# Compressed interaction network: four more product pairs split into high and low halves, nine subtracted by GpSimd and three by VectorE from PSUM

**Trace summary.** The page is one execution under the profiler, slowest core; times in us unless marked ns, Lnnn a source line. Parts: engine busy times, 40 slices in busy tenths (PEclk is TensorE's granted clock), DMA queues, the critical chain, the costliest instruction groups (busy, mean ns, idle before and its releaser), DMA issues.

```text
span 1060.0 us, 10775 instructions
## 1 busy us (share of the span) xinstructions
PE 970.8 (92%) x3176; PEld 591.6 (56%) x3176; DVE 841.8 (79%) x705; ACT 400.3 (38%) x522; POOL 795.2 (75%) x454
## 2 busy tenths in 40 slices
PE   0026999999999999999999999999999999999999
PEld 0013666665666655566666655566666666666644
DVE  2105888889888888889888888889888879888873
ACT  0313443443434443443434343343434443434322
POOL 6737888988778888988778888988766666666650
PEclk9998999999999999999999999999999999999999
DMA  6122222221222222221222222221122222222000
GB/s 158 36 69 69 68 67 67 68 49 34 57 61 67 67 67 67 67 54 33 52 62 67 67 67 67 67 54 37 47 59 63 63 63 63 63 63 57 6 0 0
DMA packets 44693, 61.31 MB, mean 58 GB/s; under 512 B 9413, under 2 KB 18101, under 8 KB 44678
## 3 DMA queue, kind: packets, MB, share of 16 engines
q1 hardware_dynamic: 34754, 56.29, 20.6%
q0 software_dynamic: 6144, 3.16, 2.3%
q10 hardware_dynamic: 3780, 1.70, 0.7%
HBM read 57.96 MB, written 3.15 MB: 58 GB/s over the span
## 4 chain that ended last, share of the span: by engine, by line
PE 72%; POOL 18%; issue 3%; DVE 3%; ACT 2%; DMA 1%; DVEq 0%; SPq 0%; POOLq 0%
PE acc L474 39%; POOL prod_lo L380 11%; PE acc L488 9%; PE acc L482 8%; PE acc L480 8%; POOL rows L359 7%; PE right L457 4%; DVE prod L618 2%; ACT prod_hi L741 2%; PE stage L429 1%; PE stage L436 1%; PE stage L443 1%; DMA left<-x_dram 1%; DVE ys L591 1%; PE right L530 0%
## 5 line engine op out<-in xcount | busy, mean ns | idle before, releaser
L380 POOL TENSOR_TENSOR prod_lo<-prod,prod_hi 128x1024 fp32r<-128x1024 f32 x256 | 611.1, 2390 | 197.7 <-ACT prod_hi L741 195.1
L618 DVE TENSOR_TENSOR prod<-right,left 128x1024 f32<-128x1024 f32 x512 | 607.8, 1219 | 112.0 <-PE right L457 35.9
L474 PE MATMUL acc<-prod,w_full 128*128 128x512 f32 x1152 | 539.2, 595 | 0.9 <-DVE prod L618 0.9
L741 ACT CAST prod_hi<-prod 128x1024 fp32r<-128x1024 f32 x256 | 268.2, 1048 | 393.1 <-DVE prod L618 345.0
L474 PEld LDWEIGHTS acc<-prod,w_full 128*128 128x128 f32 x1152 | 216.7, 190 | 175.2 <-issue 155.2
L480 PE MATMUL acc<-prod_hi,w_hi 128*128 128x512 f32 x512 | 253.8, 496 | 9.4 <-ACT prod_hi L741 9.4
L359 POOL DMA_INDIRECT rows<-in_tbl,idx x192 | 183.4, 955 | 41.0 <-issue 38.6
L482 PE MATMUL acc<-prod_hi,w_lo 128*128 128x512 f32 x512 | 202.2, 395 | 0.0
L488 PE MATMUL acc<-prod_lo,w_hi 128*128 128x512 f32 x512 | 163.7, 401 | 7.0 <-POOL prod_lo L380 5.9
L480 PEld LDWEIGHTS acc<-prod_hi,w_hi 128*128 128x128 f32 x512 | 97.0, 189 | 70.2 <-issue 43.0
L482 PEld LDWEIGHTS acc<-prod_hi,w_lo 128*128 128x128 f32 x512 | 96.7, 189 | 47.6 <-issue 30.6
(11 more groups left out here) (53 smaller groups left out, 310.2 us busy)
## 6 DMA issues: line engine op xcount, KB each, us to landing
left<-x_dram SPq DMA_DIRECT2D x192, 256.0 KB
rows<-in_tbl,idx POOLq DMA_INDIRECT x192, 2.4
x_dram<-x_full SPq DMA_DIRECT2D x32, 96.0 KB, 1.9
left<-in_L_rec_W ACTq DMA_DIRECT2D x24, 64.0 KB
prod<-in_L_rec_W SPq DMA_DIRECT2D x18, 64.0 KB
sums<-in_picks SPq DMA_DIRECT2D x1, 512.0 KB, 3.8
top<-in_W_top SPq DMA_DIRECT2D x1, 512.0 KB
top<-in_W_top SPq DMA_DIRECT2D x1, 256.0 KB
```

Source lines behind the costliest of these rows:

```text
L380: nc.gpsimd.tensor_tensor(prod_lo[:, SLOT[j]], prod[:, SLOT[j]], prod_hi[:, SLOT[j]].bitcast(F32), ALU.subtract) \
L474: last = nc.tensor.matmul(acc, w_full[:, n, e, :], prod[:, slot, e, :], start=(first and e == 0), stop=(final and e == 1))
L618: nc.vector.tensor_tensor(prod[:, SLOT[j]], r, two, ALU.mult).then_inc(multiplied, 1)
L741: nc.scalar.copy(prod_hi[:, SLOT[j]], prod[:, SLOT[j]]).then_inc(hi_ready, 1)
```

**Old kernel.**

| what | value |
|---|---|
| time, median of 3 runs | 1063.04 us (1062.27 to 1065.13) |
| the profiled execution: its time, its span | 1062.01 us, 1060.0 us |
| TensorE (PE) busy | 970.8 us, 92% |
| VectorE (DVE) busy | 841.8 us, 79% |
| ScalarE (ACT) busy | 400.3 us, 38% |
| GpSimd (POOL) busy | 795.2 us, 75% |
| chain that ended last | PE 72%, POOL 18%, issue 3%, DVE 3%, ACT 2%, DMA 1% |

**Task.**

```python
e = jnp.stack([tbl_0[ids[:, 0]], ..., tbl_47[ids[:, 47]]], axis=1)      # (512, 48, 32)
x0 = jnp.transpose(e, (0, 2, 1)); xk = x0; results = []
for i, (W, b) in enumerate(((W0, b0), (W1, b1))):
    cross = jnp.einsum('bkf,bkg->bkfg', x0, xk).reshape(512, 32, F * fv)
    z = jax.nn.relu(jnp.einsum('bkc,cd->bkd', cross, W) + b)
    if i != 1:
        xk, direct = jnp.split(z, 2, axis=2)
    else:
        direct = z
    results.append(direct)
z = jnp.concatenate(results, axis=2).sum(axis=1)                         # (512, 192)
h = jnp.concatenate([z, dense_ctx], axis=1)
h = jnp.maximum(h @ W_top1 + b_top1, 0.0)
h = jnp.maximum(h @ W_top2 + b_top2, 0.0)
y = h @ W_top3
```

**Modification.**

- Twelve of 17 pairs are split. Nine (P) have their low half subtracted by GpSimd as before. Three (D) are multiplied into a new pair of PSUM banks (`pprod`), cast from there by ScalarE, and subtracted by VectorE from PSUM. Five pairs (N) stay plain.
- The low half of a split pair is contracted two pairs later than its high half. A slot of the products is free once its low half is subtracted; high and low halves have a ring of their own.
- The rows of the tables are transposed in plain fp32 out of the gathered rows, and x is split after that, out of PSUM; before, the rows were split first and joined after. The "mix" left operand comes from DRAM with the other left operands; it was a matmul and a copy.
- The low half of y is subtracted from PSUM (`acc0`, rectified in place), not from a copy in SBUF. The copies of y and z are stored with k innermost, so the sums over k read neighbouring values.
- Eight gathers in each of six steps of a block of eight, in place of seven in each step; all loops are unrolled; the weights come laid out in the order of use.

```diff
-KIND = "PNPNPNPNPNNNPNPNP"
+KIND = "PNPNPDPNPDPNPDPNP"
-GATHERS_PER_STEP = 7
+GATHERS_PER_STEP = 8
+LOW_LAG = 2
+PE_RIGHT = {0: (13, 1), 1: (14, 1), 2: (2, 0), 3: (2, 0), 4: (2, 0), 5: (5, 0), 6: (8, 0), 7: (11, 0)}
...
+        pprod = pb("pprod", [P, 2, COLS], F32)
...
             def low(s, j):
+                n = SPLIT_NO[s, j]
+                pool.wait_ge(hi_ready, n + 1)
+                nc.gpsimd.tensor_tensor(prod_lo[:, n % SPLIT_RING], prod[:, RING_NO[s, j] % RING],
+                                        prod_hi[:, n % SPLIT_RING].bitcast(F32), ALU.subtract) \
+                    .then_inc(lo_by_pool, 1)
...
+                for n, j in enumerate(lows):
+                    for f in features[len(features) * n // len(lows):len(features) * (n + 1) // len(lows)]:
+                        gather(m, f)
+                    low(s, j)
...
+                for k in range(KT):
+                    last = nc.tensor.transpose(right[0:F, ROWS_BANK, k * P:(k + 1) * P], tile_rows(t, k), ident[:])
...
             def low_y(t):
-                nc.vector.tensor_tensor(ys[HID:P, par, :], y[0:HID, par, :], ys[0:HID, par, :].bitcast(F32),
+                nc.vector.tensor_tensor(ys[HID:P, t % 2, :], acc0[0:HID, :], ys[0:HID, t % 2, :].bitcast(F32),
                                         ALU.subtract).then_inc(y_lo, 1)
...
+                if KIND[j] == "D":
+                    if D_NO[s, j]:
+                        dve.wait_ge(lo_by_dve, D_NO[s, j])
+                    nc.vector.tensor_tensor(pprod[:], r, two, ALU.mult).then_inc(multiplied, 1)
+                    return
...
             def low(s, j):
+                nc.vector.tensor_tensor(prod_lo[:, n % SPLIT_RING], pprod[:], prod_hi[:, n % SPLIT_RING].bitcast(F32),
+                                        ALU.subtract).then_inc(lo_by_dve, 1)
...
+                    contract_high(s, j)        # hi x w_hi, hi x w_lo
+                s, j = divmod(n - LOW_LAG, NP)
+                if present(s, j) and KIND[j] != "N":
+                    contract_low(s, j)         # lo x w_hi
```

More of the change, by code:

```diff
@@ L48 @@
 NBX, NBY = F // V, HID // V
-MIX = NA
 SHIFTS = U // 2 + 1
[L53 to L63, removed]
+MIX = 0
+RIGHT = [("x", 1), ("x", 2), ("x", "mix"), ("x", 0), ("y", 0), ("y", 1), ("y", 2), ("y", 3)]
+NG, NGX = len(RIGHT), NBX + 1
+BANK = [0, 1, 2, 3, 0, 1, 2, 3]
+ROWS_BANK = 2
+PAIRS0 = [((0, 0), (1, 2)), ((0, 1), (3, 4)), ((1, 1), (1, 2)), ((1, 1), (3, 5)), ((2, 3), (MIX, 1))]
+PAIRS1 = [((NGX + b, NGX + b), (2 * i + 1, 2 * i + 2)) for b in range(NBY) for i in range(NA // 2)]
 PAIRS = PAIRS0 + PAIRS1
@@ L72 @@
 NATIVE = [j for j in range(NP) if KIND[j] == "N"]
+PLAIN_FIRST = NATIVE + SPLIT
 RING = 6
-SLOT = [j % RING for j in range(NP0)] + [j % RING for j in range(NP1)]
-assert NP0 <= RING and NP1 % RING == 0
-GATHERS_PER_STEP = 7
+SPLIT_RING = 6
+LEFTS = 3
+SLOTS = NA + 1
 ROW_BLOCKS = 2
[L78 to L87, removed]
@@ L123, in count @@
[L123 to L143, removed]
@@ L146, in before @@
[L146 to L157, removed]
-def present(s, j):
[L161 to L175, removed]
@@ L178, in has @@
-def has(s, lo, hi):
-    return not isinstance(s, int) or lo <= s <= hi
-def build(nc, ids, dense, tables, w0, b0, w1, b1, wt1, bt1, wt2, bt2, wt3, pick_c, factors_c, out):
+GATHERS_PER_STEP = 8
+LOW_LAG = 2
+DVE_LATE = 2
+PE_RIGHT = {0: (13, 1), 1: (14, 1), 2: (2, 0), 3: (2, 0), 4: (2, 0), 5: (5, 0), 6: (8, 0), 7: (11, 0)}
+PE_ROWS = 14
+ACT_X = 15
+ACT_RELU0 = 9
+ACT_RELU1 = 3
+DVE_LOW_X = 16
+DVE_LOW_Y = 13
+DVE_SUM0 = 2
+DVE_SUM1 = 6
+PICK_OF = {0: 0, 1: 1, 2: 2, 3: 3, "mix": 4}
+NPICK = 5
@@ new lines, in present, with numbered, contraction_counts @@
+def present(s, j):
+    return 0 <= s <= TILES and not (s == 0 and j >= NP0) and not (s == TILES and j < NP0)
+ORDER = [(s, j) for s in range(TILES + 1) for j in range(NP) if present(s, j)]
+def numbered(kinds):
+    some = [x for x in ORDER if KIND[x[1]] in kinds]
+    return some, {x: n for n, x in enumerate(some)}
+_, MULT = numbered("PDN")
+IN_RING, RING_NO = numbered("PN")
+SPLITS, SPLIT_NO = numbered("PD")
+_, P_NO = numbered("P")
+D_LIST, D_NO = numbered("D")
+def contraction_counts():
+    counts = {}
+    for n in range((TILES + 1) * NP + LOW_LAG):
+        s, j = divmod(n, NP)
+        if present(s, j) and KIND[j] == "N":
+            counts[s, j] = len(counts) + 1
+        s, j = divmod(n - LOW_LAG, NP)
+        if present(s, j) and KIND[j] != "N":
+            counts[s, j] = len(counts) + 1
+    return counts
@@ L277, in build @@
         tile_in = sem("tile_in")
-        rows_hi = sem("rows_hi")
-        rows_lo = sem("rows_lo")
         transposed = sem("transposed")
[L281 to L285, removed]
+        x_hi = sem("x_hi")
+        x_lo = sem("x_lo")
+        right_in = [sem(f"right_in{g}") for g in range(NG)]
         multiplied = sem("multiplied")
@@ L303, in build, with tile_rows @@
         x_dram = nc.dram_tensor("x_dram", (LEFTS, F, COLS), F32, kind="Internal").ap()
-        W0_DMAS = 2 * sum(2 * b + 1 for b in range(NBX))
-        W1_DMAS = NA * NBY
+        LEFT_DMAS = NA + NBX
+        def tile_rows(t, k):
+            m, q = divmod(t, TPB)
+            return rows[:, :, m % ROW_BLOCKS * K + q * KT + k]
         @block.sync
@@ L328, in _ @@
             sp.dma_start(top1[0:DENSE, 0, :], wt1[HID + P:HID + P + DENSE, :]).then_inc(small_in, 16)
[L330 to L341, removed]
+            for t in range(TILES):
+                slot = t % LEFTS
+                sp.wait_ge(x_stored, t + 1)
+                sp.dma_start(x_dram[slot], x_full[:]).then_inc(x_saved, 16)
+                sp.wait_ge(x_saved, 16 * (t + 1))
+                if t >= LEFTS:
+                    sp.wait_ge(multiplied, MULT[t - LEFTS + 1, NP - 1] + 1)
+                if t == 0:
+                    sp.wait_ge(padded, 2)
+                else:
+                    sp.wait_ge(left_in, 16 * LEFT_DMAS * t)
+                for a in (0, 1, 2, 3, 4, 5):
+                    sp.dma_start(left[:, slot * SLOTS + 1 + a, :],
                                  x_dram[slot, U * a:U * (a + 1), :].unsqueeze(0).broadcast_to([V, U, COLS])) \
                         .then_inc(left_in, 16)
[L345 to L350, removed]
+                for b in range(NBX):
+                    n = U * SHIFTS
+                    sp.dma_start(left[n * b:n * (b + 1), slot * SLOTS + MIX, :],
+                                 x_dram[slot, V * b + U:V * (b + 1), :].unsqueeze(1)
+                                 .broadcast_to([U, SHIFTS, COLS])).then_inc(left_in, 16)
             sp.wait_ge(top_act, TOP_CHUNKS + 1)
@@ L369, in _ @@
                 gather(0, f)
-            def step(s, gathers=()):
-                pairs = [j for j in range(NP) if KIND[j] == "P" and present(s, j)]
-                gathers = list(gathers)
-                for j in pairs:
-                    for m, f in gathers[:1]:
-                        gather(m, f)
-                    gathers = gathers[1:]
-                    pool.wait_ge(hi_ready, count("DP", s, j))
-                    nc.gpsimd.tensor_tensor(prod_lo[:, SLOT[j]], prod[:, SLOT[j]],
-                                            prod_hi[:, SLOT[j]].bitcast(F32), ALU.subtract) \
-                        .then_inc(lo_by_pool, 1)
-                for m, f in gathers:
-                    gather(m, f)
@@ L405, in _ @@
-            assert not queue
-            with pool.Fori(last_gather_step, TILES) as s:
-                step(s)
-            step(TILES)
+            pool.wait_ge(gathered[0], 16 * F)
+            pool.sem_inc(tile_in, 1)
+            for s in range(TILES + 1):
+                m = s // TPB + 1
+                lows = [j for j in range(NP) if KIND[j] == "P" and present(s, j)]
+                features = []
+                if m < NBLK:
+                    q = s % TPB
+                    features = list(range(q * GATHERS_PER_STEP, min(F, (q + 1) * GATHERS_PER_STEP)))
+                    if q == 0 and m >= ROW_BLOCKS:
+                        pool.wait_ge(transposed, (m - ROW_BLOCKS + 1) * TPB)
+                for n, j in enumerate(lows):
+                    for f in features[len(features) * n // len(lows):len(features) * (n + 1) // len(lows)]:
+                        gather(m, f)
+                    low(s, j)
+                if features and features[-1] == F - 1:
+                    pool.wait_ge(gathered[m], 16 * F)
+                    pool.sem_inc(tile_in, 1)
@@ new lines, in make_right @@
+            def make_right(s, g):
+                bank = BANK[g]
+                if g < NGX:
+                    pe.wait_ge(x_lo, s + 1)
+                    if bank == ROWS_BANK:
+                        pe.wait_ge(x_stored, min(s + 2, TILES))
+                        pe.wait_ge(x_lo, min(s + 2, TILES))
+                    if s >= 2:
+                        pe.wait_ge(multiplied, MULT[s - 1, LAST[g + NGX]] + 1)
+                    elif s == 1:
```

(194 more changed lines are left out.)

475 lines of the change are left out of this document (138 added, 337 removed).

**Forecast.** TensorE was to bound 14 steps at 28 us, GpSimd the steps with gathers at 30.6 us. From 1063, less 28, plus 10, less 9 and 1, gives 1035; forecast 1037 us, range 1015 to 1058.

**Effect.** Change in run time: +1.4%.

The changed kernel takes 1077.6 us (median, 1076.3 to 1079.0); in the same runs the kernel before takes 1062.85 us. The ratio is 1.0135, 95% interval 1.0113 to 1.0157: 1.35% slower, where 1037 us was forecast. The profiled execution took 1078.98 us, with a span of 1077.2 us, 17.2 us more than the span before.

A forecast was written before the change was run, and what follows sets the result against it.

The forecast's parts named there:

- The 14 steps without gathers go at TensorE's 28 us and save 28 us in all: Steps without gathers: TensorE sets the pace at 28 us, saving 2 us in each of 14 steps, 28 us together.
- TensorE alone would allow 28 us a tile: TensorE's work after the change: four more split pairs, join and mix matmuls and fewer waits leave about 28 us a tile.
- TensorE sets the pace before, at 30.0 us a tile: Kernel before: a tile takes 30.0 us, with TensorE busy all of it.
- GpSimd sets the pace in steps with gathers, at 30.6 us: Steps with gathers: GpSimd's nine subtractions and eight gathers take 30.6 us; 17 full steps lose 0.6 us each, 10 us.
- The lag would give back 3 us for each stretch of gathers: Stretches of six gather steps: low halves read two pairs late hide some 3 us each, 3 x 3 in all.
- The start would change little: Start of the kernel: little change, perhaps 1 us gained.
- The strongest way to be slower: VectorE, waiting for casts, keeps 4.3 us idle a tile: 31 us a tile, kernel about 1094 us; chance of slower 0.10.
- VectorE's work was put at 27 us a tile: VectorE gains three subtractions, 3.7 us a tile, and loses most of y's 2.79 us: about 27 us, just under TensorE and GpSimd.

**Why the prediction was wrong.**

The forecast was 1037 us, faster; measured were 1077.6 us, 1.35% slower than before.

- **The main cause.** The change does take work off TensorE, but it puts two other queues ahead of it. In every step ScalarE's queue has three rectifications of layer 0 (2.6 us) ahead of a cast that TensorE needs, and the ring TensorE - VectorE - ScalarE - TensorE then takes 29.1 us. In the steps with gathers GpSimd's nine subtractions and eight gathers take 30.6 us. Against the 29.3 and 30.0 us of the kernel before, the one saves almost nothing and the other loses. Moving the three rectifications one place back in ScalarE's queue, and nothing else, took the changed kernel from 1077.6 to 1057.5 us, faster than the kernel before (1063); with one subtraction less on GpSimd as well it took 1018.5 us.
- **The 14 steps without gathers go at TensorE's 28 us and save 28 us in all: this is the step that failed.** They saved nothing: together they took 1.7 us more than before. Seven of them, in the last stretch, took 28.7 to 29.1 us; three took 28.4 us; one with a dip of TensorE's clock took 30.7 us; and three right behind a stretch of gathers took 30.4, 32.7 and 30.8 us. The sum took the largest queue as the pace of a step and did not walk the path across the engines: from the right operands that TensorE makes at pair 2 of a step (pairs counted from 0), through VectorE's next seven operations, the cast of pair 9, the rectifications and the cast of pair 10, back to TensorE. With the rectifications one place later the steps away from the gathers took 27.4 us, even less than forecast.
- **What the change did to the rectifications.** In the kernel before they were two operations, 1.3 us together, and the pairs around them were plain, so the next cast behind them was that of pair 12. The change made them three (layer 0's output is also rectified in place in PSUM), writes one of them with k innermost (1.18 us instead of 0.67), moved them one place ahead, and made pairs 9 and 10 split, so that 2.6 us stood between two casts. All of this was in the code; the forecast had no term for it.
- **TensorE alone would allow 28 us a tile: right, a little high.** With both queues out of the way a tile took 27.4 us and the kernel 1000.0 us (without its later gathers).
- **TensorE sets the pace before, at 30.0 us a tile: only in part.** The 30.0 us were read from one step with gathers, where GpSimd made 30% of the chain that ended last. The steps without gathers, all TensorE's, took 29.3 us, so even at 28 us they would have saved 1.3 us each, 18 us and not 28.
- **GpSimd sets the pace in steps with gathers, at 30.6 us: right.** 30.6 us was measured, 29.1 us with the later gathers left out and 29.4 us with eight subtractions.
- **The lag would give back 3 us for each stretch of gathers, since low halves are contracted two pairs late: it did not.** The 17 full steps with gathers took 6.9 us more than before, where +1 us was forecast (10 us lost, 9 us given back). The first steps of the third stretch did hide some (29.1 and 29.4 us, where later ones took 30.6), but the step behind a stretch paid it back: 30.4, 32.7 (with a dip of the clock in it) and 30.8 us. GpSimd waits there for the last gather to land before it goes on to the next subtraction; in the middle case 5.2 us lie between the start of that gather's instruction and the next subtraction, and TensorE waited 1.84 us for a low half.
- **The start would change little: it cost 8.1 us.** Eight gathers are spread over the three subtractions of the first step, so that six of them stand between the first and the third subtraction, where the kernel before has two, and the first low half of y waits for the third. With them placed as in the kernel before, the kernel took 1072.7 us, 4.9 us less. 2.4 us more come from ahead of TensorE's first matmul; in the changed kernel three of the first nine gathers took 1.3 to 3.3 us of GpSimd instead of 0.94 us, while the weights were being loaded. That this is the loads' doing was not tried.
- **The strongest way to be slower was said to be VectorE waiting for casts: the wrong engine.** VectorE's subtractions from PSUM took 1213 ns and waited for nothing (0.0 us idle). The waiting was TensorE's, for ScalarE. VectorE's work was put at 27 us a tile, though the terms named (26.3 us before, 3.7 more, 2.1 less) give 28; 25.4 to 25.7 us were measured, since the sums over k and other operations had become shorter or gone.

**What to carry to other kernels.**

The busiest engine's work in a tile is a lower bound, not the pace: where engines hand one tile's data round (here the right operands, the products, the casts, the contraction), walk that ring once and add what stands ahead of each link in its own engine's queue. An engine that is half idle, as ScalarE is here, can still set the pace by the order of its queue, and here it cost nothing to put off the work whose result was needed later. A constant that names a place in a queue has to be looked at again when the neighbours of that place change. When two limits lie close together, taking away either one shows little (20 and 3 us here); only both together show how much was held back (59 us, and then the kernel is 45 us faster than the one before).

**What the runs showed of the hardware.**

- **TensorE's clock.** A wait of TensorE of 1.8 to 1.9 us was followed in some steps by a fall of the granted clock from 1.00 to 0.50 for 3 to 4 us, which made such a step 1.6 us longer. In the changed kernel it followed two of the seven waits of 1.93 us for a cast and one of 1.84 us for GpSimd; with eight subtractions on GpSimd, seven of fifteen waits of 1.93 us. The waits of 0.81 us in the other steps never had one behind them. With the rectifications behind the cast the clock stayed at 1.00 from 118 to 980 us, though three waits of 2.0 to 2.3 us for GpSimd were among them. What decides it these runs do not show. So an idle time of an engine in the ring can cost more than itself.
- **Subtracting from PSUM.** The low half of y took VectorE 2790 ns on average with both operands in SBUF and takes 684 ns with one of them in PSUM, by this row of the changed kernel:

```profile
L479 DVE TENSOR_TENSOR ys<-acc,ys 64x512 fp32r<-64x512 f32 x32 | 21.9, 684 | 15.9 <-ACT acc L597 15.0
```

  The Trainium skill, SBUF - State Buffer, SBUF: two separate sides, says that a VectorE operation with two SBUF inputs and a GpSimd operation that reads SBUF shut each other out for a whole instruction. The trace agrees in the main: before, the fastest, with no subtraction of GpSimd beside it, took 684 ns and the slowest 3446 ns, 2.8 us more, where one subtraction of GpSimd takes 2.4 us.
- **Sums over neighbouring values.** VectorE's reductions of 1024 elements took 2027 and 1954 ns when k was the outer index and take 1217 and 1207 ns with k innermost. With the cheaper subtraction of y this is a large part of why VectorE's busy time did not grow (841.8 and 836.6 us) though it had three subtractions more a tile. ScalarE pays for it: its rectifications that write y and z with k innermost take 1184 and 1182 ns, where they took 674 and 687 ns, and the one of y stands in the ring.
